# Sequence mixing with experts: squares on ACT, other PSUM banks and queue order, results of blocks added by a scatter

## The chip, the cores and the metric

The kernel runs on one core of a Trainium2 chip. Times are device microseconds of that core. The engines are PE (TensorE), DVE (VectorE), ACT (ScalarE), POOL (GpSimd) and SP (SyncE, which only issues transfers here).

## The reference

The input x is (8, 2048, 256) in fp32, 16384 tokens of width 256. Two layers stand one behind the other, each with a layer norm before and after and a residual sum:

```python
x = x + _layernorm(attn(_layernorm(x)))      # attn: RWKV-like
x = x + _layernorm(ffn(_layernorm(x)))       # ffn: mixture of experts
```

attn mixes each token with the one before it (three mixes), takes keys, values and receptances as 256 x 256 products, runs a linear recurrence over the 2048 tokens of a sequence in log space, multiplies by the sigmoid of the receptance and by Wo. ffn sends each token to the two best of 8 experts (softmax of x @ router, top 2), each expert being silu(x @ w1) @ w2 with inner width 256, weighs and sums the two results, and adds a shared expert, sigmoid(x @ gate_w) * ((silu(gate) * up) @ shared_down).

## The kernel before, in words

The code runs in three stages, in one program with hand-written queues: each engine has its own list of operations in a fixed order, and semaphores join them. An engine that waits holds up all that stands behind it on its list.

**The chunk loop.** The tokens are cut into 32 chunks of 512 (4 chunks are one sequence; the recurrence's state goes from one to the next). For fp32 products each operand is split into a high and a low part, and a product is three matmuls (`product`, L1192). For a chunk the path is: load xin; statistics (DVE `stats_in`, L830), scale (POOL `norm_scale`, L470), normalise (ACT `x_normed`, L575); transpose T1 (PE); split into high (ACT `turned_high`) and low (DVE `turned_low`, L919); keys, values, receptances (PE `proj`, L1227); copies out of PSUM (ACT `k_out`, `v_out`; `r_tanh`). The recurrence: running maximum as a scan (DVE `running_max`, L837), difference dl (`step_up`, L853), decays from dl (ACT `beta` L593, `alpha` L603, `own_exp` L612), two scans (DVE `sums`, `weighed_sums`), numerator, denominator, reciprocal on ACT. The result is split and multiplied by Wo (PE `out_product`, L1218), its statistics are taken out of PSUM (DVE `stats_o`, L860), then come `residual` (L864) and the statistics of x1 (`stats_h2`, L871), the normalised h2 (ACT `h2_normed`, L634), and transpose T2 with the split (`h2_high`, `h2_low`). The router product (PE `router_product`, L1259) gives logits; DVE picks the two experts (`route`, L936), PE counts ranks (`ranks`, L1285), DVE places the tokens (`place`, `weights`), and POOL writes each token's h2, weights and target rows twice by an indirect transfer into lists by expert (`scatter`, L480, 8 per chunk). The shared expert (`gate_product`, `up_product`, `shared`, `down`, `shared_out`) ends as ysh, which SP stores into d_ys. Every engine's list is a loop over i in which the steps of up to four neighbouring chunks are interleaved: PE L1301 to L1330, ACT L701 to L730, DVE L1036 to L1082, POOL L489 to L510, SP L361 to L385. The PSUM banks are four pairs: pA for K, R and the gate, pB for T1, up and down, pC for the product with Wo and T2, pD for V, the router and the ranks. `free` (L1205) makes PE wait until a bank's last reader is done.

**The block stage.** The lists are cut into 135 blocks of 256 tokens of one expert. A block is loaded by SP, transposed, multiplied by w1, put through silu, multiplied by w2 (PE `block_in`, `block_hidden`, `block_out`), weighed (DVE `y_out`, L1133), and its rows are written by POOL (L516) to their places in d_y: row 1 + token for the first choice, row 1 + N + token for the second. Padding goes to sink rows behind them. A table of the blocks' experts (DVE, L1089 to L1119) must be ready first.

**The last stage.** For each chunk SP loads the two rows of each token from d_y, the shared result from d_ys and x1; DVE sums (`total`, L1159), takes statistics, POOL scales, ACT normalises and DVE adds x1 (`final`, L1170); SP stores the result. The mean's share of the norm of o, which was left out of x1 in the loop, is added here through cst and csum (L526).

Of the kernel before, what the change touches and what calls it, by code (L numbers as in the profile page):

```python
# [14 lines left out]
P = 128  # L15
# [9 lines left out]
def rwkv_moe(nc, x, decay, u_in, mix_k, mix_v, mix_r, wkT, wvT, wrT, woT, router, w1, w2,  # L25
# [17 lines left out]
    NBP = NB + 1  # L43
    NJ = N // BLK
# [3 lines left out]
    d_ys = nc.dram_tensor("d_ys", [N, D], F32).ap()  # L48
    d_cs = nc.dram_tensor("d_cs", [N], F32).ap()

    x1_a = d_x1.rearrange("(c j p) d -> c p j d", j=NT, p=P)
    ys_a = d_ys.rearrange("(c j p) d -> c p j d", j=NT, p=P)
    x1_c = d_x1.rearrange("(c p j) d -> c p (j d)", j=NT, p=P)
    ys_c = d_ys.rearrange("(c p j) d -> c p (j d)", j=NT, p=P)
    out_c = out.rearrange("b (c p j) d -> (b c) p (j d)", j=NT, p=P)
    d_xd = nc.dram_tensor("d_xd", [E * CAP + BLK, XW], F32).ap()
    d_y = nc.dram_tensor("d_y", [2 * N + 1 + (E + NB + 1) * BLK, D], F32).ap()

    with ExitStack() as ctx:
# [18 lines left out]
        rwh = sb("rwh", [P, H, RW], F32R)  # L78
        rwl = sb("rwl", [P, H, RW], F32R)
# [38 lines left out]
        bst = sb("bst", [P, 5, NT, 6])  # L118
        mv = sb("mv", [P, 5, NT, 2])
        var = sb("var", [P, 5, NT])  # L120
        nmn = sb("nmn", [P, 5, NT])
        rstd = sb("rstd", [P, 5, NT])
        nb = sb("nb", [P, 5, NT])
        cst = sb("cst", [P, NCH, NT])
        csum = sb("csum", [P, 2, NT])
# [6 lines left out]
        ssum = sb("ssum", [P, NT])  # L132
# [7 lines left out]
        sgw = sb("sgw", [P, 2, NT])  # L140
# [21 lines left out]
        tbf = sb("tbf", [P, 2, NBP])  # L162

        PS = [ctx.enter_context(nc.psum_tensor(f"PS{i}", [P, TC], F32)) for i in range(8)]
        pA, pB, pC, pD = PS[0:2], PS[2:4], PS[4:6], PS[6:8]
# [10 lines left out]
        NP = len(loads)  # L176

# [13 lines left out]
        s_mv = [sem(f"s_mv{n}") for n in range(5)]  # L191
        s_va = [sem(f"s_va{n}") for n in range(5)]
# [22 lines left out]
        s_sc = sem("s_sc")  # L215
# [32 lines left out]
        s_st2 = sem("s_st2")  # L248
        s_sct = sem("s_sct")
# [21 lines left out]
        s_ca = [sem(f"s_ca{i}") for i in range(7)]  # L271
        s_cx = [sem(f"s_cx{i}") for i in range(7)]
        s_c0 = [sem(f"s_c0{i}") for i in range(3)]
        s_c1 = [sem(f"s_c1{i}") for i in range(3)]
        s_sum = sem("s_sum")
        s_cc = sem("s_cc")
        s_nrm = sem("s_nrm")
        s_csp = sem("s_csp")
        s_csT = sem("s_csT")
        s_cs = sem("s_cs")  # L280
# [9 lines left out]
        W_SUM, W_CWT, W_CW, W_SG = range(1, 5)  # L290
        NWT = 4
# [23 lines left out]
        EARLY = 4  # L315
        NS = 7
        accC = [old[2 * i] for i in range(NS)]
        xC = [old[2 * i + 1] for i in range(NS)]
        y0C = [flat(t) for t in (kk, vv, tr)]
        y1C = [flat(t) for t in (dl, al, be)]  # L320
# [3 lines left out]
        csT = flat(hf)[:, 0:P]  # L324
# [10 lines left out]
        def _(sp):  # L335
# [25 lines left out]
            for i in range(-1, NCH + 2):  # L361
                if 1 <= i <= E:

                    raw = wel[:, (i - 1) * 1024:i * 1024].bitcast(F32)
                    for k, src in enumerate((w1[i - 1], w2[i - 1])):
                        sp.dma_start(raw[:, k * H * D:(k + 1) * H * D].rearrange("p (a n) -> p a n", a=H), src_mat(src)
                                     ).then_inc(s_we, 16)
                if i == NCH + 1:
                    tails()
                if on(i + 2):  # L370
                    sp.wait_ge(s_nx, n(i + 1, NT, NT))
                    sp.dma_start(xin[:, :, :], x_v[i + 2]).then_inc(s_x, 16)
                if on(i - 1):
                    sp.wait_ge(s_x1, n(i - 1, NT, NT))
                    sp.dma_start(x1_a[i - 1], x1[:, :, :]).then_inc(s_st1, 16)
                if on(i - 2):
                    sp.wait_ge(s_ys, n(i - 2, NT, NT))
                    sp.dma_start(ys_a[i - 2], ysh[:, :, :]).then_inc(s_st2, 16)
                if on(i):
                    if i:  # L380
                        sp.wait_ge(s_st1, 16 * i)
                        sp.wait_ge(s_h2, n(i - 1, NT, NT))
                    else:
                        sp.wait_ge(s_wl, NP)
                    sp.dma_start(x1[:, :, :], x_v[i]).then_inc(s_xr, 16)  # L385
# [3 lines left out]
            sp.wait_ge(s_tail, 16 * (E + 1))  # L389

# [8 lines left out]
            def load_rest(c):  # L399
                sp.dma_start(accC[c % NS], ys_c[c]).then_inc(s_ca[c % NS], 16)  # L400
                sp.dma_start(xC[c % NS], x1_c[c]).then_inc(s_cx[c % NS], 16)

            for b in range(NB):
                load_block(b)
                if b == 8:

                    sp.wait_ge(s_csT, 1)
                    sp.dma_start(d_cs.rearrange("(q p) -> q p", p=P), csT).then_inc(s_cs, 16)
                    sp.wait_ge(s_st1, 16 * NCH)
                    sp.wait_ge(s_st2, 16 * NCH)  # L410
                    sp.wait_ge(s_dn, NCH)
                    sp.wait_ge(s_shl, n(NCH - 1, 2, 2))
                    for c in range(EARLY):
                        load_rest(c)
                if b == 16:
                    sp.wait_ge(s_cs, 16)
                    with nc.allow_non_contiguous_dma(reason="four constants each, once"):
                        sp.dma_start(cst[:, :, :], d_cs.rearrange("(c p j) -> p c j", j=NT, p=P)).then_inc(s_cs, 16)
# [3 lines left out]
            for c in range(NCH + 3):  # L422
                if c < NCH:
                    if c >= 3:
                        sp.wait_ge(s_sum, 2 * (c - 2))
# [1004 lines left out]
```

## Time and profile before

| | |
|---|---|
| three runs | 2021.91 median (2017.48 to 2032.96) us |
| the profiled execution | 2011.69 us, its span 2009.9 us |
| mean granted clock of PE | 0.886 |
| PE busy | 1628.0 us (81%) |
| DVE busy | 1619.6 us (81%) |
| ACT busy | 1213.9 us (60%) |
| POOL busy | 1026.1 us (51%) |
| transfers | 270.62 MB, mean 135 GB/s |

The shares are averages over three stages with different limits: the chunk loop to about 1300 us, the block stage to about 1790, the last stage to the end. The rows below are to be read stage by stage. Starts are in us from the span's start. The length of a matmul in the trace reaches over the start of the next one, since they are pipelined: what one costs is the distance between two starts.

### The profile page before, as it was taken

How to read it: one execution, taken by the hardware profiler on the slowest of the kernel's cores; microseconds unless marked ns; L12 is line 12 of the kernel's file. 1: busy time of each engine (PE TensorE's matmuls, PEld its weight loads, DVE VectorE, ACT ScalarE, POOL GpSimd, SP SyncE). 2: the span in 40 equal slices, each digit the busy share in tenths (PEclk: the TensorE clock that was granted, in tenths of full speed). 3: DMA queues.
4: the chain of work that ended last, by engine and by line, in shares of the span. 5: the costliest groups of instructions: out<-in, count | busy, mean ns of one | idle time of the engine just before them, and what ended most of it. 6: DMA issues, size and time to landing. Idle time of an engine off the chain costs nothing.

```text
span 2009.9 us, 35048 instructions
## 1 busy us (share of the span) xinstructions
PE 1628.0 (81%) x10021; PEld 1437.9 (72%) x10021; DVE 1619.6 (81%) x4073; ACT 1213.9 (60%) x2006; POOL 1026.1 (51%) x1112
## 2 busy tenths in 40 slices
PE   4899999999999899999999987589999999930000
PEld 3677877887787788788788776489999999930000
DVE  4888888888888888888888877567888878858877
ACT  4666666566666666666666665357777777723333
POOL 1354454345454445445445434246666666646665
PEclk9999899899999999899899998689999999975555
DMA  3133233123222223223223211356555555559997
GB/s 89 51 101 116 78 105 107 65 82 101 75 85 98 75 76 104 79 79 104 75 79 105 76 62 68 126 199 163 160 163 157 163 161 158 161 196 380 406 380 276
DMA packets 148940, 270.62 MB, mean 135 GB/s; under 512 B 21712, under 2 KB 92752, under 8 KB 148752
## 3 DMA queue, kind: packets, MB, share of 16 engines
q1 hardware_dynamic: 123504, 197.31, 30.7%
q0 software_dynamic: 25248, 71.07, 9.5%
q8 instruction: 85, 1.39, 0.3%
q14 instruction: 103, 0.84, 0.1%
HBM read 144.37 MB, written 123.94 MB: 133 GB/s over the span
## 4 chain that ended last, share of the span: by engine, by line
PE 37%; DVE 22%; POOL 18%; issue 11%; DMA 6%; ACT 4%; SPq 1%; DVEq 0%; ACTq 0%; POOLq 0%
PE PS L1198 15%; POOL d_xd L486 12%; PE PS L1371 10%; PE PS L1391 10%; DVE bst L821 5%; PE PS L1349 3%; DVE st L891 3%; POOL rstd L475 2%; DVE x L868 2%; ACT L697 2%; DVE h2l L934 2%; POOL var L472 2%; DVE st L879 2%; DMA al<-d_y 2%; DMA be<-d_y 2%
## 5 line engine op out<-in xcount | busy, mean ns | idle before, releaser
L486 POOL DMA_INDIRECT d_xd<-h2n,ixs x256 | 270.4, 1056 | 512.6 <-DVE sgw L1004 424.2
L1198 PE MATMUL PS<-hTh,wqh 128*128 128x512 f32 x768 | 306.4, 399 | 9.0 <-DVE hTl L928 9.0
L1198 PE MATMUL PS<-hTl,wqh 128*128 128x512 f32 x768 | 306.0, 398 | 0.0
L1198 PE MATMUL PS<-hTh,wql 128*128 128x512 f32 x768 | 305.7, 398 | 0.0
L472 POOL TENSOR_SCALAR var<-mv 128x4 f32<-128x4 f32 x128 | 105.7, 826 | 254.6 <-DVE mv L826 245.7
L1198 PEld LDWEIGHTS PS<-hTh,wqh 128*128 128x128 f32 x768 | 146.0, 190 | 41.7 <-issue 5.7
L475 POOL TENSOR_TENSOR rstd<-var,mhalf 128x4 f32<-128x4 f32 x128 | 170.1, 1329 | 10.7
L1198 PEld LDWEIGHTS PS<-hTh,wql 128*128 128x128 f32 x768 | 145.7, 190 | 35.5
L1198 PEld LDWEIGHTS PS<-hTl,wqh 128*128 128x128 f32 x768 | 145.9, 190 | 31.8
L516 POOL DMA_INDIRECT d_y<-xin,ixb x90 | 104.3, 1159 | 81.3 <-DVE xin L1138 64.7
L1198 PE MATMUL PS<-h2h,wgh 128*128 128x512 f32 x256 | 130.4, 509 | 0.3 <-ACT tr L657 0.3
L516 POOL DMA_INDIRECT d_y<-nx,ixb x90 | 105.8, 1175 | 45.2 <-DVE nx L1138 30.6
L516 POOL DMA_INDIRECT d_y<-x,ixb x90 | 103.2, 1146 | 48.5 <-DVE x L1138 31.4
L1198 PE MATMUL PS<-h2l,wgh 128*128 128x512 f32 x256 | 120.9, 472 | 0.0
L1198 PE MATMUL PS<-h2h,wgl 128*128 128x512 f32 x256 | 120.1, 469 | 0.0
L1198 PE MATMUL PS<-rwh,h2h 128*128 128x10 f32 x256 | 72.8, 285 | 53.8 <-DVE h2l L934 53.8
L640 ACT ACTIVATE h2n<-x,nb,rstd 128x256 f32<-128x256 f32 x128 | 66.5, 590 | 70.6 <-POOL nb L478 70.6
L1391 PE MATMUL PS<-weh,h2h 128*128 x360 | 106.0, 294 | 0.0
L1198 PEld LDWEIGHTS PS<-rwh,h2h 128*128 128x128 f32 x256 | 60.3, 236 | 60.6 <-issue 60.6
L1391 PE MATMUL PS<-weh,h2l 128*128 x360 | 101.6, 282 | 0.0
L1391 PE MATMUL PS<-wel,h2h 128*128 x360 | 101.3, 281 | 0.0
L664 ACT ACTIVATE hf<-PS 128x512 f32<-128x512 f32 x64 | 38.4, 600 | 91.8 <-PE PS L1198 91.8
(297 smaller groups left out, 5797.3 us busy)
## 6 DMA issues: line engine op xcount, KB each, us to landing
xin<-in_L_attn_x SPq DMA_DIRECT2D x32, 512.0 KB, 4.1
x<-in_L_attn_x SPq DMA_DIRECT2D x32, 512.0 KB, 3.9
d_x<-x SPq DMA_DIRECT2D x32, 512.0 KB, 2.9
d_ys<-ysh SPq DMA_DIRECT2D x32, 512.0 KB, 2.9
kk<-d_xd SPq DMA_DIRECT2D x34, 272.0 KB
vv<-d_xd SPq DMA_DIRECT2D x34, 272.0 KB
tr<-d_xd SPq DMA_DIRECT2D x34, 272.0 KB
dl<-d_xd SPq DMA_DIRECT2D x33, 272.0 KB
```

The lines of the kernel that those rows point to most:

```text
L472: g.tensor_scalar(var[:, w, :], mv[:, w, :, 1], EPS, None, ALU.add).then_inc(s_va[w], 1)
L475: g.tensor_tensor(rstd[:, w, :], var[:, w, :], mhalf[:, :], ALU.pow).then_inc(s_rs[w], 1)
L486: g.indirect_dma_start(d_xd, bass.IndirectOffsetOnAxis(ap=ixs[:, k:k + 1], axis=0), h2n[:, j, :], None).then_inc(s_sct, 16)
L516: g.indirect_dma_start(d_y, bass.IndirectOffsetOnAxis(ap=ixb[:, w % 8, j:j + 1], axis=0), yb[w % 3][:, j, :], None).then_inc(s_yo[w % 3], 16)
L640: A.activation(h2n[:, j, 0:D], x1[:, j, :], ACT.Identity, bias=nb[:, 2, j:j + 1], scale=rstd[:, 2, j:j + 1]).then_inc(s_h2, 1)
L697: A.preload_act_table_set("natural_log_exp_and_others")
L821: V.bn_stats(bst[:, w, j, :], tile(j)).then_inc(s_bst[w], 1)
L891: V.tensor_tensor_scan(st[:, 1, a, 1:TC + 1], al[:, a, :], kk[:, a, :], st[:, 1, a, 0:1], ALU.mult, ALU.add).then_inc(s_sc, 1)
L1198: ins = mm_(out_ap, l, r, start=(k == 0), stop=(k == len(todo) - 1))
L1349: ins = nc.tensor.transpose(PS[t % 2][:, a * D + j * P:a * D + (j + 1) * P], xb[t % 4][:, j, a * P:(a + 1) * P], ident[:, :])
L1371: ins = mm_(hidB[u % 3][:, f * D:(f + 1) * D], l, r, start=(k == 0), stop=(k == len(todo) - 1))
L1391: ins = mm_(outB[w % 3][:, j * D:(j + 1) * D], l, r, start=(k == 0), stop=(k == len(todo) - 1))
```

## The change

It has five parts.

1. The squares for the norms of o and of x1 are summed on ACT (`squares_o`, `squares_h2`, Square with an accumulated sum) instead of statistics on DVE. For o the mean is taken out of Wo's columns beforehand (`wom`); for x1 the mean is known from the first norm (`nmx`). The constants cst, csum, d_cs and their transposition go.
2. The eight PSUM banks are given out one by one (pK, pV, pR, pO, pG, pU, pN, pT1, pT2, pRT), and products are issued by halves.
3. The router's high and low weights stand side by side (`rwp`), so that a token tile needs 2 products of 20 columns and 2 of 10 instead of 6 of 10.
4. All five lists have another order, and a chunk passes five rounds instead of four. own_value waits for alpha and beta.
5. Half of the shared expert's result (`ssum` holds the doubled denominator) is stored into both rows of each token in d_y; the blocks' scatter adds to it (compute_op add). The sinks are 16 blocks instead of 144, and are set to zero at the start. The last stage loads two rows and x1; six pairs of buffers instead of three, eight early x1 instead of four with ys.

```diff
+        pK = [PS[5], PS[0]]
+        pV = [PS[6], PS[4]]
+        pR = [PS[4], PS[3]]
+        pO = [PS[3], PS[0]]
+        pG = [PS[6], PS[1]]
+        pU = [PS[2], PS[3]]
+        pN = [PS[7], PS[4]]
+        pT1 = [PS[5], PS[0]]
+        pT2 = [PS[7], PS[1]]
+        pRT, pRK = PS[5], PS[5]
...
+            sp.wait_ge(s_hz, 1)
+            for k in range(0, NSINK, 2):
+                w = min(2, NSINK - k)
+                at = 2 * N + 1 + k * BLK
+                sp.dma_start(d_y[at:at + w * BLK, :].rearrange("(p j) d -> p j d", p=P),
+                             flat(hf)[:, 0:2 * w * D].rearrange("p (j d) -> p j d", d=D)).then_inc(s_sink, 16)
...
+                    for s in range(2):
+                        sp.dma_start(ys_a[s, i - 6], ysh[:, :, :]).then_inc(s_st2, 16)
...
+            sp.wait_ge(s_st2, 32 * NCH)
...
                     g.indirect_dma_start(d_y, bass.IndirectOffsetOnAxis(ap=ixb[:, w % 8, j:j + 1], axis=0),
-                                         yb[w % 3][:, j, :], None).then_inc(s_yo[w % 3], 16)
+                                         yb[w % 3][:, j, :], None, compute_op=ALU.add).then_inc(s_yo[w % 3], 16)
```

The new functions on ACT, and DVE's new wait:

```diff
+            def squares_o(m):
+                if m:
+                    act.wait_ge(s_va[1], m)
+                for j in range(NT):
+                    act.wait_ge(s_O, n(m, 2, j // 2 + 1))
+                    if n(m, NT, j) >= 2:
+                        act.wait_ge(s_sqo, n(m, NT, j) - 1)
+                    A.activation(sqo[:, 0, j % 2, :], o_tile(j), ACT.Square, accum_out=sq[:, 0, j:j + 1]).then_inc(s_sqo, 1)
+            def squares_h2(m):
+                act.wait_ge(s_x1, n(m, NT, NT))
+                act.wait_ge(s_nb[0], m + 1)
...
+                    A.activation(sqo[:, 1, j % 2, :], x1[:, j, :], ACT.Square, bias=nmx[:, m % 4, j:j + 1],
+                                 accum_out=sq[:, 1, j:j + 1]).then_inc(s_sqh, 1)
...
             def own_value(i):
                 dve.wait_ge(s_v, n(i, 2, 2))
                 dve.wait_ge(s_E, n(i, 2, 2))
+                dve.wait_ge(s_be, i + 1)
+                dve.wait_ge(s_al, i + 1)
```

The new lists, in which each call stands under its `on(...)`:

- ACT, round i: own_exp(i-1), v_out(i-1), squares_o(i-2), alpha(i-1), beta(i-1), routed_exps(i-3), gate_weight(i-3), x_normed(i), a table load, gate(i-3), r_tanh(i-1), turned_high(i), a table load, reciprocal(i-1), squares_h2(i-2), shared_out(i-4), rw_high(i-1), k_out(i), h2_normed(i-2), shared_high(i-3), h2_high(i-2).
- DVE, round i: h2_low(i-3), stats_in(i), own_value(i-1), route(i-3), residual(i-2), place(i-3), weights(i-3), sums(i-1), weighed(i-1), denominator(i-1), turned_low(i), weighed_sums(i-1), numerator(i-1), gated(i-1), receptance(i-1), shared(i-3), receptance_low(i-1), running_max(i), step_up(i), shared_low(i-3).
- POOL, round i: scale_h2(i-3), scale_o(i-2), scale_in(i), scatter(i-3, 0), scatter(i-3, 1).
- The experts' weights are split in rounds 32 and 33, on ACT and on DVE.

PE's new list, and the router product:

```diff
+                    both = pRT[:, j * 2 * RW:(j + 1) * 2 * RW]
+                    for a in range(H):
+                        mm_(both, h2h[:, a, at], rwp[:, a, :], start=(a == 0), stop=False)
+                    for a in range(H):
+                        ins = mm_(both[:, 0:RW], h2l[:, a, at], rwp[:, a, 0:RW], start=False, stop=(a == H - 1))
...
+            for i in range(NCH + 4):
+                if on(i - 2):
+                    free((i - 1, s_k, 2, 2), (i - 1, s_hl, 3, 3), (i - 3, s_x1, NT, 4))
+                    out_product(i - 2, 1)
+                if on(i - 3):
+                    free((i - 1, s_k, 2, 1), (i - 1, s_hl, 3, 2), (i - 4, s_pl, NPL, L_TB), (i - 4, s_ro, NRO, R_LG))
+                    router_product(i - 3)
+                    free((i - 4, s_mul, 2, 1))
+                    gate_up_product(i - 3, 1, 0, pU, s_up)
...
+                    gate_up_product(i - 3, 0, 0, pG, s_gt)
...
+                    gate_up_product(i - 3, 0, 1, pG, s_gt)
...
+                    ranks(i - 3)
+                if on(i - 1):
...
+                    proj(2, i - 1, 0, pR, s_pr)
...
+                    proj(2, i - 1, 1, pR, s_pr)
+                if on(i):
...
+                    T1(i, 0)
...
+                    T1(i, 1)
+                if on(i - 4):
...
+                    down(i - 4, 0)
...
+                    down(i - 4, 1)
+                if on(i - 3):
...
+                    gate_up_product(i - 3, 1, 1, pU, s_up)
+                if on(i):
...
+                    proj(0, i, 0, pK, s_pk)
...
+                    proj(0, i, 1, pK, s_pk)
...
+                    proj(1, i, 0, pV, s_pv)
...
+                    proj(1, i, 1, pV, s_pv)
+                if on(i - 2):
...
+                    T2(i - 2, 0)
...
+                    T2(i - 2, 1)
                 if on(i - 1):
...
+                    out_product(i - 1, 0)
```

The last stage:

```diff
-                V.tensor_tensor(y0C[c % 3], y0C[c % 3], y1C[c % 3], ALU.add).then_inc(s_sum, 1)
-                dve.wait_ge(s_ca[c % NS], 16 * (c // NS + 1))
...
-                V.tensor_tensor(oC[c % NO], y0C[c % 3], accC[c % NS], ALU.add).then_inc(s_sum, 1)
...
+                V.tensor_tensor(oC[c % NO], y0C[c % NY], y1C[c % NY], ALU.add).then_inc(s_sum, 1)
```

## Rows read from the trace of the kernel before

**Rows 1.** Busy time by stretch, with granted clock, DMA share and GB/s at the end.

```profile
500.00:900.00 400.00, 375.27 (x2055) 316.96 (x2054) 346.52 (x902) 262.95 (x433) 187.53 (x208) 0.94 0.25 84
...
1344.00:1404.00 60.00, 60.00 (x496) 58.63 (x495) 48.54 (x124) 42.43 (x70) 39.98 (x34) 1.00 0.59 154
...
1820.00:1900.00 80.00, 0.00 (x0) 0.00 (x0) 65.83 (x141) 26.68 (x52) 50.16 (x61) 0.50 1.02 406
```

**Rows 2.** Chain of waits: start and length in us of pieces, first and twenty-ninth router product.

```profile
83.64 7.28 PE PS L1198 x36
...
1147.96 7.27 PE PS L1198 x36
```

**Rows 3.** Timeline of PE: start, length, instruction, in brackets the wait ahead of it.

```profile
697.54 0.24 PE L1198 MATMUL PS<-rwh,h2h 128*128 128x10 f32 x1 [1.71 <-DVE h2l L934]
...
700.21 0.48 PE L1198 MATMUL PS<-h2h,wgh 128*128 128x512 f32 x1
...
707.81 0.40 PE L1198 MATMUL PS<-hTh,wqh 128*128 128x512 f32 x1
...
713.44 0.28 PE L1198 MATMUL PS<-woh,rkh 128*128 128x256 f32 x1
...
716.29 0.40 PE L1198 MATMUL PS<-hTh,wqh 128*128 128x512 f32 x1
...
730.64 1.06 PE L1189 MATMUL PS<-ident,h2n 128*128 128x128 f32 x8
...
734.30 0.24 PE L1198 MATMUL PS<-rwh,h2h 128*128 128x10 f32 x1 [1.72 <-DVE h2l L934]
```

**Rows 4.** PE by stretch: busy time, granted clock, DMA share, GB/s.

```profile
736.00:738.00 2.00, 2.00 (x11) 0.50 0.00 0
```

**Rows 5.** Timeline of ACT in one period.

```profile
721.94 1.05 ACT L573 COPY vv<-PS 128x512 f32<-128x512 f32 x2
722.88 1.34 ACT L608 ACTIVATE al<-dl,posw 128x512 f32<-128x512 f32 x2
...
725.22 1.56 ACT L590 ACTIVATE ysh<-PS,sgw 128x256 f32<-128x256 f32 x4
...
730.40 1.32 ACT L616 ACTIVATE ee<-dl,vec 128x512 f32<-128x512 f32 x2
731.63 1.04 ACT L650 CAST h2h<-PS 128x512 fp32r<-128x512 f32 x2
```

**Rows 6.** DVE: three timeline rows, one period by stretch, and the statistics' group.

```profile
735.46 1.22 DVE L908 SCALAR_TENSOR_TENSOR dl<-ee,vv 128x1024 f32<-128x1024 f32 x1
739.06 0.20 DVE L945 COPY lg<-PS 128x40 f32<-128x40 f32 x1 [2.38 <-PE PS L1198]
...
741.21 1.23 DVE L899 SCALAR_TENSOR_TENSOR be<-ee,st 128x1024 f32<-128x1024 f32 x1
...
715.00:752.50 37.50, 35.69 (x190) 30.29 (x189) 31.69 (x85) 23.95 (x40) 16.93 (x21) 0.91 0.25 83
...
L821 DVE BATCH_NORM_STATS2 bst<-PS 128x6 f32<-128x256 f32 x128 | 45.6, 419 | 29.1 <-PE PS L1198 29.1
```

**Rows 7.** DMA queues: packets, MB, time as a share of 16 engines.

```profile
q0 software_dynamic: 25248, 71.07, 9.5%
```

**Rows 8.** Timeline of POOL in the block stage, two blocks in succession.

```profile
1320.90 1.07 POOL L516 DMA_INDIRECT d_y<-nx,ixb  x1 [0.71 <-DVE nx L1138]
...
1324.31 1.07 POOL L516 DMA_INDIRECT d_y<-x,ixb  x1 [0.71 <-DVE x L1138]
```

**Rows 9.** Edges of the stages, from the timelines of PE, ACT and SP.

```profile
31.68 0.77 PE L1198 MATMUL PS<-hTh,wqh 128*128 128x512 f32 x1 [5.28 <-DVE hTl L928]
...
1199.90 0.40 PE L1198 MATMUL PS<-hTh,wqh 128*128 128x512 f32 x1
...
1303.63 0.59 ACT L741 CAST hTh<-PS 128x512 fp32r<-128x512 f32 x1 [7.86 <-PE PS L1349]
...
1784.35 0.33 SPq L426 DMA_DIRECT2D kk<-d_y  x1
```

More of the change, by code:

```diff
@@ L176, in rwkv_moe @@
         NP = len(loads)
+        EORDER = list(range(E))
         s_const = sem("s_const")
@@ L691, in rw_high @@
                 if i:
-                    act.wait_ge(s_O, i)
+                    act.wait_ge(s_O, n(i - 1, 2, 2))
                 act.wait_ge(s_rw, i + 1)
                 copy(rkh[:, :, :], ee[:, :, 0:TC]).then_inc(s_rkh, 1)
-            for i in range(-2, NCH + 1):
+            for i in range(NCH + 4):
+                if on(i - 1):
+                    own_exp(i - 1)
+                    v_out(i - 1)
+                if on(i - 2):
+                    squares_o(i - 2)
+                if i == NCH + 1:
+                    experts_high(EORDER[4:7])
+                if on(i - 1):
+                    alpha(i - 1)
+                    beta(i - 1)
+                if on(i - 3):
+                    routed_exps(i - 3)
+                    gate_weight(i - 3)
+                if on(i):
+                    x_normed(i)
+                A.preload_act_table(ACT.Silu)
+                if on(i - 3):
+                    gate(i - 3)
+                if on(i - 1):
+                    r_tanh(i - 1)
+                if on(i):
+                    turned_high(i)
@@ L711, in _ @@
-                if on(i + 1):
-                    beta(i + 1)
-                    v_out(i + 1)
-                    alpha(i + 1)
-                if on(i - 1):
-                    shared_out(i - 1)
-                if on(i):
-                    h2_normed(i)
-                if on(i + 1):
-                    own_exp(i + 1)
-                if on(i):
-                    h2_high(i)
-                if on(i + 2):
-                    turned_high(i + 2)
-                A.preload_act_table(ACT.Silu)
@@ L1035, in shared_low @@
                                     ).then_inc(s_shl, 1)
-            for i in range(-2, NCH + 2):
+            for i in range(NCH + 3):
+                if on(i - 3):
+                    h2_low(i - 3)
+                if on(i):
+                    stats_in(i)
                 if on(i - 1):
-                    weighed_sums(i - 1)
+                    own_value(i - 1)
+                if on(i - 3):
+                    route(i - 3)
                 if on(i - 2):
-                    h2_low(i - 2)
+                    residual(i - 2)
                 if i == NCH + 1:
-                    experts_low(range(6, E))
+                    experts_low(EORDER[3:E])
+                if on(i - 3):
+                    place(i - 3)
+                    weights(i - 3)
+                if on(i - 1):
+                    sums(i - 1)
+                    weighed(i - 1)
+                    denominator(i - 1)
                 if on(i):
@@ L1210, in down @@
+            def down(m, half):
                 pe.wait_ge(s_shh, m + 1)
                 pe.wait_ge(s_shl, n(m, 2, 2))
[L1212 to L1218 removed]
+                tokens_product(pN, half, shh, shl, wdh, wdl).then_inc(s_dn, 1)
```

561 lines of the change are left out of this document (254 added, 307 removed).

## The prediction

> **What bounds the kernel now.** I read the page first, then the table by stretches, the chain of waits, and the timelines of the four engines over one period. The profiled execution took 2011.7 us, its span 2009.9. Three stages make it up, and each has its own limit. In the chunk loop PE is busy 375 of 400 us and DVE 347 [rows 1]; the router and gate products of chunk 0 start at 83.6 and those of chunk 28 at 1148.0, so over 28 periods a chunk costs 38.0 us [rows 2]. In the block stage PE is busy 60.0 of 60 us [rows 1]; two scatters leave POOL each 3.41 us [rows 8]. In the last stage no matmul runs and the DMA engines are full, at 406 GB/s [rows 1].
>
> What the 38.0 us are made of: at full clock 24 matmuls of 512 columns take 5.63 us, 24 of 256 columns 2.85, the router's 24 products 2.67 [rows 3]. A chunk has 96 of the first kind (22.5), 48 of the second (5.7), the router (2.7), two sets of transposes of about 1.0 and the ranks (0.3): 33.2 us. PE waits 1.7 us more before the router for the halves of h2 [rows 3]. That is 34.9; the other 3.1 are small gaps and stretches at the lower of the two clock levels: after that wait and the narrow router products the granted clock falls to 0.50, that is 1.2 GHz [rows 4].
>
> **The change, part by part.** PE: the router needs 16 products instead of 24, 0.9 us less. Its own work is then 32.3 us. The banks no longer tie K and R, or T1 and the shared expert, together. DVE loses two of three sets of statistics; it was not the limit, so I count nothing. POOL has fewer small operations, nothing again. ACT gets eight squares. No row shows a Square with an accumulated sum. The nearest is the copy of four 128x256 tiles out of PSUM, 1.56 us [rows 5]; I take 1.8 for four, with 1.5 and 2.9 as ends, since an extra accumulator step could only add.
>
> **The new loop's cycle.** What matters is the order, so I walk the queues from V(i), each operation at its row's pitch. On ACT, h2_high(i-2) stands ahead of own_exp(i), and it waits for T2(i-2), which PE does after K(i) and V(i). Then ACT runs own_exp (1.2), v_out (0.9), four squares of o (1.8), alpha (2.3) [rows 5] and beta, which has alpha's three operations and is priced like it. DVE's own_value now waits for alpha and beta, since it overwrites dl; behind it in DVE's queue stands route(i-2), and behind route's m12 stand, on PE, the ranks and everything after them. The walk: PE from ranks to T2: ranks 0.3, R 5.6, T1 1.1, down 2.8, half of up 1.4, K 5.6, V 5.6, gaps 0.4, together 22.8. T2 and h2_high to their end 1.7; ACT to the end of beta 8.7 (10.4). own_value 1.2 and route 2.2 with their latencies 3.4 [rows 6]. The ring closes at 36.6 us at full clock, 4.3 above PE's own 32.3. PE will stand about 4 us before the ranks. DVE and ACT alone close at 34.2: own_exp to beta 8.7, then DVE to dl(i+1) 25.5. That is its busy 31.7 in a period of 37.5 less two sets of statistics at 1.8, plus 1.6 of gaps between small operations, less the 4.2 of shared_low, h2_low and stats_in, which lie outside [rows 6]. This is 2.4 inside the other ring. POOL's eight scatters and its scales end in time for h2_normed.
>
> To this comes the lower clock. Before, the difference of the observed period and the sum was 3.1. Now the idle time lies ahead of the ranks and R, which are on the ring; a low stretch in the router and gate part would be hidden by the wait, one after it costs its full half. I take 1.7 us (ends 0 and 3.4). A period of 38.3: no better than before.
>
> Filling: keys(0) started at 31.7 [rows 9]; the changed preparation of Wo and the zeroing of the sinks put it at 33. The first three rounds lack the later stages; the same walk gives K(1) 24, K(2) 52 and K(3) 86 us after K(0). K(31) then starts at 33 + 86 + 28 x 38.3 = 1191, where it was 1199.9 [rows 9]: 9 us gained.
>
> Draining: from K(31) to the first block's copy were 103.7 us [rows 9]. Now chunk 31 passes two more rounds. Its h2 waits for the eight scatters of chunk 30, which start at +65 and take 10 on POOL (the price of one, with its issue, is that of [rows 8]); h2(31) is ready at +82, the ranks at +89, the low half of the shared product at +97, the tables at +107, and the blocks must now wait for the doubled store of ysh: +111, with low clock +115. 11 us lost. The sink zeroing (8 DMAs on SP at the start, ahead of the first x1 load) lies beside preparation; without that cover it would cost 4.2 MB at 400 GB/s, 10 us. The second store of ysh sits in SP's queue, 0.5 us per chunk, nobody waits for it before the blocks.
>
> The last stage: before, a chunk moved five transfers of 0.524 MB, 6.45 us at 406 GB/s [rows 1]. The ys load goes, four remain. After the last block's scatter 32 x 3 + 28 x 2 = 152 transfers remained, 196 of the 225.6 us from the first load at 1784.3 to the end [rows 9]; the other 29 are gaps and the tail. Now x1 of eight chunks comes early and 32 x 3 + 24 = 120 remain, 155 us; with six buffers ahead I leave 22 for gaps and tail. 177, a gain of 48. DVE's 65.8 of 80 us [rows 1] are 5.3 per chunk; with one add fewer it has 4.1, below the 5.2 of DMA, and doesn't take over. The Trainium skill ("DMA: Bandwidth & Descriptors", Specifications) states an HBM limit per core of about 358 GB/s; by it this stage would take 176 + 22, a gain of 27, and the sum would be 21 us higher. The trace moved 406 for 80 us on end, so the measurement decides.
>
> The block stage: the scatters add instead of writing. No row shows one. Below: the same as a plain scatter, 1.07 us each. Above: twice. POOL's period of 3.41 has 0.71 of idle [rows 8]; I take the same price, since what POOL makes, a list from 128 indices, is the same. For the engines: the software queue took 9.5% of the span for both kinds of scatter [rows 7]; half of it, 95 us in 440, is 0.22 of this stage. Doubled, the share rises from 0.59 [rows 1] to 0.81, still below PE.
>
> **Sum.** 2011.7 - 9 + 11 - 48 = 1965.7, 46 less. The profiled execution was 10 us faster than the median of 2021.9; against that median I forecast 1976.
>
> **Rivals.**
> First, slower: the accumulating scatter makes POOL the bound of the block stage. Place: POOL's queue behind y_out. It decides from 0.36 us more per scatter; at 0.52 it has eaten the gain; at 0.8, 2 x 0.8 - 0.71 = 0.9 for 135 blocks, +120: 2096. For it: only 0.71 us of slack. Against: none of the addition is POOL's own work. The Trainium skill (same page, Rules for kernel authors) says that an accumulate reads its destination and writes it later; that is traffic, and by it the share is that of my doubled case. Chance 0.12.
> Second, the clock: PE stands 4 us in each period, and the lower level then lasts for R and T1 too, 1.7 us more: 28 x 1.7 = +48, 2024. For it: 1.7 us of idle and the router sufficed before. The dearer squares (+1.1) lead to the same place. Chance 0.18.
> Third, faster: the ring does not close because ACT is ahead of my walk, and PE is the bound at 32.3 + 1.7 with small gaps, 34.5: 28 x 3.8 = -106, 1870. For it: each matrix product has a free bank. Against: own_value's waits stand in the code ahead of route. Chance 0.13.
> Other mixtures 0.07, the forecast 0.50.
>
> **Numbers.** The forecast's own range is 1940 to 2011 (period 37.0 to 39.5). 1905 to 2060 takes in the second rival and the near parts of the first and third. A change of 1% (20 us) is about what this kernel's runs can tell. Faster: the forecast's case less its upper end, 0.46, the third, and a part of the mixtures, together 0.63; same 0.18, from the second rival and the forecast's upper end; slower 0.19, the first rival and the rest of the second.
>
> **What would show it.** The matmuls of the ranks wait about 4 us for m12 in each period; DVE's own_value waits 4 to 6 us for ACT's beta; the period of K is 38. If PE waits nowhere over 1 us, the third rival holds. The scatters into d_y stay at 1.07 us with idle between; if they last over 1.4 and PE is below 58 of 60 us, the first. The granted clock below 0.90 in the loop speaks for the second. The last stage from its first load lasts 177 us at about 400 GB/s; if the rate falls there, the bound was the chain DVE, POOL, ACT. The prediction is wrong if the squares bring table loads of 1.3 us, or if the zeroing delays x or the weights.

## The result

The changed kernel takes **2007.42 us** (median of 11 runs, 2003.21 to 2010.76) against 2021.83 before (median of 11, 2017.48 to 2036.22): ratio 0.9917, 95% interval 0.9894 to 0.994. That is 14.4 us less, where 46 were forecast. The profiled execution took 2007.57 us, its span 2005.4. Before's profiled execution was 10 us below its own median, so between the two traces only 4.5 us of span are to be found, not 14.

The page of the changed kernel, sections 1 and 3 (busy us, share of the span; then queue, packets, MB, share of the DMA engines):

```profile
PE 1567.1 (78%) x9764; PEld 1374.0 (69%) x9764; DVE 1460.7 (73%) x3533; ACT 1324.7 (66%) x2519; POOL 1009.1 (50%) x985
...
q1 hardware_dynamic: 132688, 201.37, 30.0%
q0 software_dynamic: 51168, 71.07, 20.1%
```

The software queue, which carries only POOL's scatters, has twice the packets and twice the share of before [rows 7]. Four marks divide the traces: the first matmul of K(0), that of K(31) (K(i) is the product that gives the keys of chunk i), ACT's copy of the first block, and the first load of d_y. In the changed kernel they are, from the chain of waits, PE's timeline, ACT's and SP's (start us, duration us, engine, line, tile):

```profile
29.36 10.76 PE PS L1251 x37
```

```profile
1175.63 0.39 PE L1251 MATMUL PS<-hTh,wqh 128*128 128x512 f32 x1
```

```profile
1303.35 0.59 ACT L798 CAST hTh<-PS 128x512 fp32r<-128x512 f32 x1 [17.43 <-PE PS L1395]
```

```profile
1838.32 0.33 SPq L432 DMA_DIRECT2D kk<-d_y  x1
```

Against [rows 9] this gives a ledger of the two spans:

| stretch | before | after | change | forecast |
|---|---|---|---|---|
| start to K(31) | 1199.9 | 1175.6 | -24.3 | -9 |
| K(31) to the first block's copy | 103.7 | 127.7 | +24.0 | +11 |
| first block's copy to the first load of d_y | 480.7 | 535.0 | +54.3 | 0 |
| from there to the end | 225.6 | 167.1 | -58.5 | -48 |

The loop won what its drain lost, and the last stage won what the block stage lost. The third row is the miss: the forecast has 0 there. The stretches of the changed kernel that answer to [rows 1] (stretch, its length, busy us of PE, PE's weight loads, DVE, ACT, POOL, granted clock, DMA share, GB/s):

```profile
500.00:900.00 400.00, 355.15 (x1985) 301.72 (x1983) 309.00 (x735) 301.51 (x615) 161.40 (x182) 0.96 0.30 100
...
1500.00:1560.00 60.00, 57.28 (x457) 53.88 (x455) 42.09 (x111) 39.34 (x65) 50.49 (x32) 1.00 0.87 146
1880.00:1960.00 80.00, 0.00 (x0) 0.00 (x0) 65.13 (x159) 32.50 (x63) 45.23 (x64) 0.50 1.03 418
```

In the loop PE has become less busy (355 of 400 us, before 375), though the period is shorter: it has less to do and waits. In the block stage PE is no longer full, and POOL's 50.5 us are a full engine, since each scatter has 0.30 us of issue before it that isn't counted busy: 32 of them make 9.6. POOL's timeline there:

```profile
1499.96 1.55 POOL L539 DMA_INDIRECT d_y<-nx,ixb  x1 [0.30 <-issue]
1501.82 1.55 POOL L539 DMA_INDIRECT d_y<-nx,ixb  x1 [0.30 <-issue]
1503.67 1.55 POOL L539 DMA_INDIRECT d_y<-x,ixb  x1 [0.30 <-DVE xin L1196]
```

Before, the first scatter of a block took 1.07 us with 0.71 of idle ahead of it, of which 0.30 are issue [rows 8]. The second took 1.33 there, a row that [rows 8] leaves out:

```profile
1322.28 1.33 POOL L516 DMA_INDIRECT d_y<-nx,ixb  x1 [0.30 <-issue]
```

Over the 135 blocks the first scatter took 1.04 us in the mean before and the second 1.28; now 1.62 and 1.57. The rows shown have 1.55, one starts 1.85 after the other, and two make a block of 3.70 where PE's work is 3.41.

The loop, one period. The chain of waits has a piece of 78 matmuls in each; the first and the last of 27, 26 periods apart, give 37.54 us (before 38.0 [rows 2], forecast 38.3):

```profile
158.03 15.44 PE PS L1251 x78
...
1134.15 15.44 PE PS L1251 x78
```

ACT, DVE and PE in one period (start us, duration us; in brackets the idle time before and who ended it):

```profile
699.48 1.08 ACT L698 CAST h2h<-PS 128x512 fp32r<-128x512 f32 x2 [2.09 <-PE PS L1243]
700.44 1.35 ACT L638 ACTIVATE ee<-dl,vec 128x512 f32<-128x512 f32 x2
...
702.62 0.41 ACT L677 ACTIVATE sqo<-PS 128x256 bf16<-128x256 f32 x1
702.90 0.23 ACT L677 ACTIVATION_READ_ACCUMULATOR sqo<-PS 128x1 f32 x1
...
704.06 1.38 ACT L630 ACTIVATE al<-dl,posw 128x512 f32<-128x512 f32 x2
...
707.79 1.06 ACT L622 ACTIVATE be<-be 128x1024 f32<-128x1024 f32 x1
```

```profile
709.38 1.23 DVE L969 SCALAR_TENSOR_TENSOR dl<-ee,vv 128x1024 f32<-128x1024 f32 x1 [6.20 <-ACT be L622]
710.53 0.23 DVE L1007 TENSOR_REDUCE lg<-PS 128x40 f32<-128x80 f32 x1
...
712.52 0.19 DVE L1026 TENSOR_TENSOR m<-mm 128x32 bf16<-128x32 f32 x1
```

```profile
712.86 0.19 PE L1319 MATMUL PS<-m,lowb 128*128 128x32 bf16 x1 [4.39 <-DVE m L1026]
...
713.15 0.77 PE L1251 MATMUL PS<-hTh,wqh 128*128 128x512 f32 x1
```

Read downwards these are the ring of the prediction: h2's copy waits for T2, beta's last operation ends at 708.9, own_value has waited 6.2 us for it, route stands behind, and the ranks have stood 4.39. The first matmul after the wait takes 0.77 us, where the same shape takes 0.39 at full clock. The table by stretches says the same (busy PE, granted clock, DMA share, GB/s):

```profile
708.50:712.80 4.30, 0.00 (x0) 1.00 0.01 2
712.80:716.00 3.20, 3.14 (x18) 0.50 0.23 81
716.00:722.00 6.00, 6.00 (x35) 0.98 0.58 180
```

After 4.3 us in which PE did nothing the granted clock was 0.50, that is 1.2 GHz, for 3.2 us and then back at 2.4: 1.6 us lost. Such a stretch follows each of the 27 waits of 4.0 to 4.4 us in the loop. The Trainium skill ("TensorE: Matmul & The Clock Gate", Why this matters for your kernels) warns of idle gaps between bursts of matmuls for this reason; by that rule the trace agrees.

### The profile page after: what moved, and what is told of

It reads as the page before. It is cut to its first block, busy times and chain, and to the rows that moved or that the text cites. A ratio compares the mean times of both kernels' runs of the same rounds, so it can differ in the third digit from the quotient of the medians.

```text
span 2005.4 us, 34797 instructions
## 1 busy us (share of the span) xinstructions
PE 1567.1 (78%) x9764; PEld 1374.0 (69%) x9764; DVE 1460.7 (73%) x3533; ACT 1324.7 (66%) x2519; POOL 1009.1 (50%) x985
## 3 DMA queue, kind: packets, MB, share of 16 engines
q0 software_dynamic: 51168, 71.07, 20.1%
HBM read 127.53 MB, written 144.85 MB: 136 GB/s over the span
## 4 chain that ended last, share of the span: by engine, by line
PE 42%; POOL 15%; ACT 12%; issue 11%; DMA 10%; DVE 7%; SPq 2%; DVEq 1%; POOLq 0%; ACTq 0%
PE PS L1251 37%; POOL d_y L539 14%; PE PS L1243 3%; ACT be L619 2%; DMA dl<-d_y 2%; ACT al L630 2%; ACT sqo L677 2%; DMA d_y<-x,ixb 2%; ACT be L622 2%; ACT vv L594 2%; DMA shh<-d_y 2%; DMA be<-d_y 2%; DMA d_y<-xin,ixb 1%; DMA d_y<-nx,ixb 1%; PE PS L1417 1%
## 5 line engine op out<-in xcount | busy, mean ns | idle before, releaser
L515 POOL DMA_INDIRECT d_xd<-h2n,ixs x256 | 306.2, 1196 | 381.8 <-DVE h2n L1066 307.0
L1251 PE MATMUL PS<-hTh,wqh 128*128 128x512 f32 x768 | 331.8, 432 | 14.9 <-DVE hTl L989 9.3
L539 POOL DMA_INDIRECT d_y<-xin,ixb x90 | 144.2, 1603 | 66.2 <-DVE xin L1196 39.3
L539 POOL DMA_INDIRECT d_y<-x,ixb x90 | 142.3, 1581 | 28.9 <-issue 23.5
L539 POOL DMA_INDIRECT d_y<-nx,ixb x90 | 142.2, 1580 | 27.6 <-issue 23.7
L969 DVE SCALAR_TENSOR_TENSOR dl<-ee,vv 128x1024 f32<-128x1024 f32 x32 | 39.2, 1225 | 141.5 <-ACT be L622 141.3
L705 ACT ACTIVATE tr<-PS 128x512 f32<-128x512 f32 x64 | 38.3, 600 | 120.1 <-PE PS L1251 120.1
L1251 PE MATMUL PS<-h2h,wgh 128*128 128x512 f32 x256 | 105.3, 411 | 0.0
L1251 PE MATMUL PS<-h2l,wgh 128*128 128x512 f32 x256 | 102.3, 400 | 0.0
L1319 PE MATMUL PS<-m,lowb 128*128 128x32 bf16 x32 | 5.8, 180 | 120.8 <-DVE m L1026 120.8
L1417 PE MATMUL PS<-hTh,shh 128*128 128x256 f32 x272 | 83.0, 305 | 17.7 <-DVE shl L1206 16.8
```

The source lines that it names most:

```text
L515: g.indirect_dma_start(d_xd, bass.IndirectOffsetOnAxis(ap=ixs[:, k:k + 1], axis=0), h2n[:, j, :], None).then_inc(s_sct, 16)
L539: g.indirect_dma_start(d_y, bass.IndirectOffsetOnAxis(ap=ixb[:, w % 8, j:j + 1], axis=0), yb[w % 3][:, j, :], None, compute_op=ALU.add).th ...
L969: V.scalar_tensor_tensor(out=dl[:, :, :], in0=ee[:, :, 0:TC], scalar=EBOUND, in1=vv[:, :, :], op0=ALU.min, op1=ALU.mult).then_inc(s_ev, 1)
L1251: ins = mm_(out_ap, l, r, start=(k == 0), stop=(k == len(todo) - 1))
L1417: ins = mm_(hidB[u % 3][:, f * D:(f + 1) * D], l, r, start=(k == 0), stop=(k == len(todo) - 1))
```

## Was the price of the blocks POOL's

My theory after the result: the 54 us are POOL's own time in the adding scatters, 0.48 each, which makes it the bound. Three kernels took the add away, halved the number of adds, and halved their bytes.

**Writing in place of adding**

```diff
-                                         yb[w % 3][:, j, :], None, compute_op=ALU.add).then_inc(s_yo[w % 3], 16)
+                                         yb[w % 3][:, j, :], None).then_inc(s_yo[w % 3], 16)
```

> The changed kernel with its 270 block scatters writing instead of adding (the rows of d_y then hold the expert's part alone; the half of the shared result is overwritten). My theory: the add costs POOL 0.48 us per scatter, which makes POOL the bound of the block stage at 3.71 us a block. Then the scatters last 1.07 us again, PE is busy over 59 of 60 us at 3.41 to 3.45 a block, the stage from the first block's copy to the first load of d_y falls from 535 to about 487 us, and the whole kernel is 45 to 50 us faster than the changed one: about 1960. Rival: the stage is slower through memory traffic or the halved rows' stores and not through POOL; then taking the add away gives less than 20 us. Rival: the last stage's gain came at the price of something in the block stage that is not the add (the eight loads of x1 in a burst): the stage stays above 520.

Measured: 1954.53 us (median of 4), ratio to before 0.9664 (0.9611 to 0.9717), 52.9 below the changed kernel. The block stage runs from 1305.67 to 1783.26, 477.6 us, 57.4 less than with the add. POOL has its idle time back:

```profile
1503.07 1.01 POOL L539 DMA_INDIRECT d_y<-nx,ixb  x1 [0.72 <-DVE nx L1196]
1504.39 1.38 POOL L539 DMA_INDIRECT d_y<-nx,ixb  x1 [0.30 <-issue]
1506.48 1.01 POOL L539 DMA_INDIRECT d_y<-x,ixb  x1 [0.71 <-DVE x L1196]
```

Two scatters in 3.41 us, as in [rows 8]. Over the stage the first scatter of a block takes 1.02 us in the mean and the second 1.28, as before. The add is the whole of the block stage's loss; the burst of eight loads of x1 is still in this kernel, and its rival falls. The gain was somewhat above what I had written.

**Half of the adds**

```diff
-                                         yb[w % 3][:, j, :], None, compute_op=ALU.add).then_inc(s_yo[w % 3], 16)
+                                         yb[w % 3][:, j, :], None, **(dict(compute_op=ALU.add) if j == 0 else {})).then_inc(s_yo[w % 3], 16)
```

> The changed kernel with only the first of each block's two scatters adding (the second writes, so half of the rows lack the shared part). If each adding scatter costs POOL 0.48 us more by itself, the two take 1.55 and 1.07, with 0.60 of issue 3.2 us a block: below PE's 3.41, so PE bounds the stage again and the stage is as long as with no add at all, about 487 us; whole kernel 1955 to 1965. If the cost were the traffic of the adds (the engines read a row and write it), half the adds would give half the gain: stage 510, about 1985.

Measured: 1958.26 us (one run), the block stage 1303.75 to 1786.87, 483.1 us. Half of the adds cost a tenth of the 57.4, not half:

```profile
1500.74 1.57 POOL L539 DMA_INDIRECT d_y<-xin,ixb  x1 [0.31 <-issue]
1502.62 0.98 POOL L539 DMA_INDIRECT d_y<-xin,ixb  x1 [0.30 <-issue]
```

1.57, 0.98 and two issues are 3.16 (3.26 with the stage's means of 1.68 and 0.98), below PE's 3.41: PE is full again (60.00 of 60 us from 1500 on), with 135 adds in the stage. The price has a threshold, as that of an engine's time has, and doesn't grow with each add.

**Half of the bytes**

```diff
+            d_yh = d_y.rearrange("r (k f) -> (r k) f", k=2)
...
-                    g.indirect_dma_start(d_y, bass.IndirectOffsetOnAxis(ap=ixb[:, w % 8, j:j + 1], axis=0),
-                                         yb[w % 3][:, j, :], None, compute_op=ALU.add).then_inc(s_yo[w % 3], 16)
+                    g.indirect_dma_start(d_yh, bass.IndirectOffsetOnAxis(ap=ixb[:, w % 8, j:j + 1], axis=0),
+                                         yb[w % 3][:, j, 0:D // 2], None, compute_op=ALU.add).then_inc(s_yo[w % 3], 16)
```

> The changed kernel with each adding scatter moving 128 elements of a row in place of 256 (half of every row is left out and rows go to other places of d_y). If POOL's 1.55 us is the making of twice as many descriptors (one per row to read, one to write), it stays at 1.55 with half of the bytes and the stage stays at 535 us: whole kernel within 10 us of the changed one. If POOL is held back by the engines that carry the data (a full queue), the scatter gets shorter with fewer bytes, towards 1.1 to 1.3 us, and the stage comes down by 20 to 45 us.

Measured: 2015.94 us (one run), the block stage 540.3 us (1305.46 to 1845.79), 5 more than in the changed kernel: its scatters last 1.63 us in the mean, the changed kernel's 1.59, and why stays open. The page has 53.38 MB in q0 where the changed kernel has 71.07, and the same 51168 packets. POOL doesn't notice the missing bytes:

```profile
1502.48 1.55 POOL L540 DMA_INDIRECT d_y<-nx,ixb  x1 [0.30 <-issue]
1504.33 1.55 POOL L540 DMA_INDIRECT d_y<-x,ixb  x1 [0.30 <-DVE cwb L1187]
```

So the 1.55 us don't go with the data. Nor were the DMA engines the bound: their share over the block stage was 0.84 in the changed kernel and is 0.62 here, and the stage is no shorter. What the time goes with is the add itself, and the packets of q0 go with it too: 25248 for 526 writing scatters (before and the first experiment) are 48 each; with 270 of them adding there are 51168, with 135 there are 38208, so 96 more for each add, in both. That POOL spends the 1.55 us on making a longer list is the likely reading, but no run parts the length of the list from the add.

## Was the loop the predicted ring

The changed kernel's order leaves PE 32 us of work in a period of 37.5. If that is the ring, cutting it anywhere must show.

**A member made shorter**: the four squares of o leave the stretch between h2's copy and beta.

```diff
-                if on(i - 2):
-                    squares_o(i - 2)
...
                     alpha(i - 1)
                     beta(i - 1)
+                if on(i - 2):
+                    squares_o(i - 2)
```

> The changed kernel with own_value in its old place, but the four squares of o moved on ACT from ahead of alpha to behind beta; nothing left out. If the period is the ring through T2, h2's copy, own_exp, v_out, squares, alpha, beta, own_value, route and ranks, then every microsecond taken off a member of it comes off the period: the squares take 1.44 us, so the ranks wait 3.0 in place of 4.4 us and the period falls from 37.5 to 36.1 or a little under (the lower clock may go with it, 35.5): 28 periods give 40 to 55 us, about 1955 to 1965. Rival: the place of own_value on DVE mattered by what else DVE did with the time (its own ring), and ACT's squares are not on any ring: no change, 2005. Rival: residual, which waits for the squares, becomes late and holds place and the banks: slower by 1 us a period.

Measured: 1965.07 us (median of 4), ratio to before 0.9723 (0.967 to 0.9777), 42 below the changed kernel. The pieces of 78 matmuls, 26 periods apart, and what the ranks wait for (us in all, times, longest us; 120.8, 30 and 4.4 in the changed kernel):

```profile
154.54 15.44 PE PS L1251 x78
...
1093.30 15.44 PE PS L1251 x78
```

```profile
PE PS L1319 <- DVE m L1026: 78.8, 30, 2.9
```

The period is 36.11 us, 1.43 less; the squares take 1.44. The longest wait fell by 1.5. Of the two ends that I had named, 36.1 and 35.5, it is the upper: the lower clock stayed. It no longer comes after every wait, though: of the loop's 27 waits, now 2.5 to 2.9 us long, 23 are followed by a stretch at 0.50, and six of these stretches last twice as long, so that about as much is lost as before.

**The ring opened**: on DVE own_value gives way to route.

```diff
-                if on(i - 1):
-                    own_value(i - 1)
                 if on(i - 3):
                     route(i - 3)
...
                 if on(i - 3):
                     place(i - 3)
+                if on(i - 1):
+                    own_value(i - 1)
+                if on(i - 3):
                     weights(i - 3)
```

> The changed kernel with own_value(i-1) moved on DVE from ahead of route(i-3) to behind place(i-3); nothing is left out. My theory of the ring (T2, h2's copy, four squares, alpha, beta, own_value, route, ranks): the matmuls of the ranks wait 4.4 us for route, which stands behind own_value's wait for beta. With route ahead, that wait goes, PE is the bound, and the period falls from 37.5 to 34.5 to 35.5 us: 28 periods give 55 to 85 us, about 1930 to 1950. Rival: DVE and ACT alone close at 34.2 us plus the small waits, and h2's copies wait for PE anyway; the period falls only to 36.5, 28 us less. Rival: the wait of the ranks is cover for nothing, and the clock (a stretch at the lower level after the router) takes what the wait gave: period 37, under 15 us.

Measured: **1841.91 us** (median of 4, 1840.45 to 1848.24), ratio to before 0.9116 (0.9064 to 0.9169), 165.5 below the changed kernel, twice what I had written. The loop by stretches, and the chain's pieces:

```profile
500.00:900.00 400.00, 399.03 (x2342) 341.85 (x2341) 368.10 (x858) 349.47 (x717) 183.46 (x212) 1.00 0.36 119
```

```profile
147.26 15.43 PE PS L1252 x78
...
975.54 15.44 PE PS L1252 x78
```

PE is busy 399 of 400 us at a granted clock of 1.00, and 26 periods of 31.86 us lie between the two rows. That is PE's own work, which the prediction had at 32.3. The 5.7 us that left the period are the wait (4.0 in the mean, 120.8 us in 30 times) and the lower clock behind it (1.6 by the stretch above). My expectation had left 2.5 to 3.5 us of small waits and low clock in the period, and neither was there. The rival with DVE and ACT closing at 34.2 falls: in this order own_value starts without a wait, as its time is filled with route, residual and place, which came after it before:

```profile
712.08 0.19 DVE L1026 TENSOR_TENSOR m<-mm 128x32 bf16<-128x32 f32 x1
715.89 1.23 DVE L969 SCALAR_TENSOR_TENSOR dl<-ee,vv 128x1024 f32<-128x1024 f32 x1
```

## The drain and the loads in a burst

From K(31) to the first block's copy the changed kernel took 127.7 us where 115 were forecast, and the kernel with the ring opened has the same 127.7 (K(31) at 1011.42, copy at 1139.16). Its SP has nine stores of zeros behind the last store of ysh:

```profile
1287.31 8.63 SPq L360 DMA_DIRECT2D d_xd<-vv  x8
1295.98 0.43 SPq L361 DMA_DIRECT2D d_xd<-vv  x1
1299.31 0.37 SPq L413 DMA_DIRECT2D kk<-d_xd  x1
```

These rows are the changed kernel's own. The prediction had the tables at +107 and the blocks at +111; the tables were there at +114 (1289.6) and the first load, with the zeros ahead of it, at +123.7. The kernel before had the same nine stores:

```profile
1286.80 9.05 SPq L350 DMA_DIRECT2D d_xd<-vv  x8
```

There they ran while DVE made the tables, which were ready at 1295.7, and so cost next to nothing; in the changed kernel the tables are ready 2.3 us after the first of these stores is issued.

**Zeros and low halves moved**

```diff
+                if i == NCH + 5:
+                    tails()
...
-            tails()
...
-                if i == NCH + 1:
-                    experts_low(EORDER[3:E])
                 if on(i - 3):
                     place(i - 3)
...
+                if i == NCH + 1:
+                    experts_low(EORDER[3:E])
```

> Own_value late as before, and two things between the loop and the blocks: the nine stores of zeros behind the last rows of each expert go into SP's queue ahead of the last two stores of ysh, and DVE's last five low halves of the experts' weights stand behind weights(30) in place of ahead of place(30). Nothing left out. With the stores' 9.9 us (nine at 1.09) no longer behind ysh's last tile the first block's load moves from 1135.0 to about 1126, and the scatters of chunk 30 start 5 to 6 us earlier, which moves h2 of chunk 31 and all that follows: 12 to 15 us, about 1828. Rival: both lie beside another wait (the landing of the last scatters, the tables at 2.2 us a reduction): under 6 us.

Measured: 1834.84 us (median of 4), 7.1 below the 1841.91: half of it. The first load comes at 1128.84, not 1126, since SP still waits 4.8 us for ysh's last store to land. The scatters of chunk 30 start 5.0 earlier (1074.75, before 1079.77), but h2 of chunk 31 only 3.0, because three of these scatters now run beside DVE's low halves and last 1.3 to 2.0 us in place of 1.0.

**The loads of x1 spread over the blocks**

```diff
-                    for c in range(NS):
-                        load_rest(c)
+                if b >= 8 and b % 8 == 0 and b // 8 <= NS:
+                    load_rest(b // 8 - 1)
```

> Own_value late, and the eight loads of x1 issued one every eight blocks in place of all at block 8. Nothing left out. In the changed kernel POOL and PE stood 9 to 10 us for the ninth block's load, which queues behind those 4.2 MB; as POOL bounds the stage and never catches up, the gain is 7 to 9 us: about 1834. Rival: the same traffic spread out delays the adding scatters' landing, and y_out waits for the buffer: no gain.

Measured: 1837.35 us (median of 4), 4.6 below. The block stage is 525.9 us (1140.52 to 1666.46) against 533.3 (1139.16 to 1672.42), 7.4 less, as expected. The changed kernel's stretch of the burst, with the columns as above (PE busy 20.20 of 30 us, POOL 17.86, at 197 GB/s):

```profile
1330.00:1360.00 30.00, 20.20 (x157) 19.60 (x156) 16.97 (x42) 13.49 (x23) 17.86 (x13) 0.83 0.83 197
```

Of the 7.4 the medians show 4.6; the rest lies inside the spread of the runs. The kernel before, run beside each group, took 2022.55 us beside this section's starting point (1841.91), 2020.36 beside the next three kernels and 2020.22 beside the last two, so some 2 us of such small differences can belong to the group and not to the edit.

**All together**

> All of these together: own_value late, zeros and low halves moved, x1's loads spread. The gains lie in three different stages and add up: 1842 less 13 less 8, about 1820. If the two small ones share a wait, 1828.

Measured: 1829.08 us (median of 4), 12.8 below the 1841.91; 7.1 and 4.6 make 11.7, so the two add up. It is not the 1820 that I had written, since each of the two gave about half of what I had put in.

**One wait more**

```diff
-            sp.wait_ge(s_st2, 32 * NCH)
...
+            pool.wait_ge(s_st2, 32 * NCH)
             for w in range(NB):
```

> The version with own_value late, zeros and low halves moved and x1's loads spread, with one wait more moved: the wait for the last stores of ysh stands on POOL ahead of its first adding scatter, in place of on SP ahead of the first block's load. Nothing left out. In the trace of the drained version SP waits 4.6 us for that landing while the first scatter comes 13 us after the first block's copy, so the wait is covered there: 4 to 6 us less, about 1824. Rival: the first loads then wait for the landing of chunk 31's scatters or of the zeros, which came at the same time: under 2 us, 1828.

Measured: **1825.54 us** (median of 4, 1823.65 to 1828.89), ratio to before 0.9039 (0.9008 to 0.907). This is the fastest kernel here, 182 us below the changed one and 195 below before. The step itself gave 3.5 us by medians. The intervals of the two kernels touch, and in the traces the first block's copy is 2.4 earlier (1129.96, was 1132.36) while the first load of d_y comes at the same 1657.95 in both, so how much of the step is a gain stays open.

**The same without the add**

> The same with the 270 block scatters writing instead of adding (the shared part of the result is overwritten). If POOL's extra time in the adding scatters is independent of the loop, it costs here what it cost in the changed kernel, 50 us or a little less, since the stall for x1's burst, which POOL could not make up, is gone: 1775 to 1785. Rival: in this version the adds' price fell with the burst: under 40 us, above 1785.

Measured: 1768.08 us (one run), 57.5 below. The block stage is 468.8 us (1129.83 to 1598.60) against 528.0. The price in the stage is 59.2 us, where it was 57.4, in a kernel whose loop has lost 5.7 us a period and whose burst is gone; it didn't fall with the burst, and at 50 or less I had put it too low.

## Why the prediction was wrong

By its own steps:

- **The block stage is the step that failed**: "I take the same price, since what POOL makes, a list from 128 indices, is the same." It isn't: an adding scatter took 1.59 us in the mean, a writing one 1.16, with 96 packets more each, and no less with half of the bytes. I had the mechanism as the first rival, at 0.12, but its slack was misread from [rows 8]. Of the 0.71 us of idle, 0.30 are issue, which comes ahead of every scatter, and the block's second scatter is 1.28 and not 1.07. POOL's own need per block was 1.04 + 1.28 + 0.60 = 2.92 us, 0.49 under PE's 3.41, so the rival decides from 0.25 us more per scatter and not from 0.36. By the rival's own formula 0.48 gives 135 x (2 x 0.48 - 0.71) = 34 us; with the means it is 135 x (1.62 + 1.57 + 0.60 - 3.41), about 50 of the 54. The stage is made up as follows: 270 scatters with their issue are 510 us, 13.6 lie between the first copy and the first scatter, 8 is what POOL stood beyond its issue for the burst's blocks, and 2 pass from the last scatter to the first load; these make the 535. Before, 135 blocks at PE's 3.41 were 460 of the 481, and POOL stood for its burst there too, 9.4 us. With this term in the sum it reads -9 + 11 + 54 - 48 = +8 against the -4.5 of the traces. Between two far ends I had chosen the one for which I had a reason, though the row had only 0.71 us of room at most and the other end was worth 120 us.
- The upper case of the DMA engines' share was too low: doubled, I had said 0.81, and 0.87 was measured, in a stage that POOL stretched. q0 took 20.1% of the 16 engines' span against 10.0% with writing scatters, 403 against 195 us, so half of the scatters grew from about 98 to some 306 us: three times, as their packets did. At PE's pace these engines would, by an estimate from these shares, have been near full, and no run here tries it. The Trainium skill ("DMA: Bandwidth & Descriptors", Rules for kernel authors) says that an accumulate reads its destination and writes it later. The trace doesn't show that read: HBM's read bytes are 127.53 MB with the adds and without, and only the packets are more. The same page ("Anatomy of one DMA — SWDGE (gpsimd) path") calls descriptor generation a small and variable part of such a transfer's time. Here POOL's 1.55 us for each bound the stage; if they are that part, it was not small, and the measurement decides.
- The ring held: period 37.54 (38.3 forecast), ranks waiting 4.0 in the mean and 4.39 in the period shown (4), own_value 6.2 there (4 to 6), lower clock 1.6 (1.7), squares 1.44 (1.8, a member that I had too dear). The second and third rivals fell with it.
- Filling: K(31) came at 1175.6, not 1191. K(0) was 3.6 earlier (29.4), 28 periods were 21.3 shorter, and the first three rounds 9 longer (95 against 86).
- Draining: +24 where I had +11. Up to h2(31) the walk held (+82.2, forecast +82). Then router and gate ran at the lower clock (the router's products took 3.4 us, in the loop 1.7; the 18 of gate and up behind them 6.2, in the loop of the kernel with own_value late 4.2), for which I had 4 us in all; the ranks were done at +96, not +89, and the nine stores of zeros, which I had left out, stood in SP's queue.
- The last stage: 167.1 us, not 177. The engines moved 418 GB/s there, before 406; 120 transfers at that rate take 150, and gaps and tail were 17, not 22. The Trainium skill's limit ("DMA: Bandwidth & Descriptors", Specifications) of about 358 GB/s per core would, as an estimate, have made it 198; by this trace too the measurement decides.

The end stayed within the range, and the sign was right, but that is in part luck: the loop came 15 us better than forecast and the last stage 10, the drain 13 worse, and together they hid 13 of the 54; the forecast's own 1940 to 2011 was a range for other periods of the loop, not for a slower block stage. The scatter part as a whole, halves in d_y and adds to them, is by the stages worth nothing: 58.5 us won in the last stage, 53 to 57 paid in the blocks. No run takes it out as a whole. And the new order, which gave the loop 24 us to K(31), held 165 back behind one call on DVE's list.

## What to carry to other kernels

When an engine has little slack in each round, price a new form of its instruction by both ends and let the far end's cost, not the reason for the near end, set its chance. Read the whole round of that engine for the slack, its second instruction as well as its first, and take the issue off the idle time. A wait that stands on one engine ahead of short work that another engine needs can cost the full wait and then the clock behind it: look in the list of waits for the engine that should be the bound, follow it back to the first instruction that waits for nothing it uses, and move that one back in its queue. Here a free buffer for each product didn't help until every queue's order let it.

## What the runs showed of the hardware

- A scatter of 128 rows by indices with an add held POOL for 1.55 us at least and 1.59 in the mean, a writing one in the same place for 0.95 to 1.47 and 1.16 in the mean, with 0.30 of issue ahead of each. With half of the bytes a row the add still took 1.55 at least. q0 counts 144 packets for it against 48.
- An ACT operation with an accumulated sum is followed by a second instruction of 0.23 us in the trace, which costs next to nothing: four squares with four of them took 1.44 us, less than four scaled copies of such tiles (1.56 [rows 5]).
- The granted clock fell to 0.50 for 3.2 us after PE had stood 4.3 us, and did so in each period; after waits of 2.5 to 2.9 us it fell in 23 of 27. Without that wait it was 1.00 over 400 us, through the 16 narrow router products. The kernel before had 24 of them behind a wait of 1.7 us, and which of the two brought its low clock [rows 4] these runs don't settle.
- Three of POOL's scatters lasted 1.3 to 2.0 us, not 1.0, while DVE made its 128x1024 low halves beside them.
